# Normalisations applied by ScalarE, second experts' zeroing and packing moved into the attention, side steps placed anew

## The diff under test

VectorE no longer applies the norms: it computes only the shift, minus mean times inverse root, for the four tiles of a half sequence in one small operation (written over var_eps), and ScalarE applies scale and shift with one activation for each tile. The zeroing of the second experts' sorted rows and the packing of their weights leave the prologue for positions 1.35 to 13.65, in the attention of sequence 0; the first gather now waits for that zeroing, since both use the buffer y. All positions of the side steps, and some offsets within the attention, are other numbers.

```diff
--- before.py
+++ after.py
@@ -187,8 +187,8 @@
 
 
 
-KEY = dict(score=(-0.12, 0.25, 0.37, 0.75), values=(0.12,), sums=(0.49,), max=(0.42,),
-           take=(0.46, 0.8, 1.16, 1.6, 1.96), row=(-1.39, -0.76), ahead=(2.5,))
+KEY = dict(score=(-0.18, 0.01, 0.25, 0.39), values=(0.18,), sums=(0.55,), max=(0.73,),
+           take=(0.58, 1.04, 0.79, 1.66, 2.08), row=(-1.39, -1.01), ahead=(2,))
 
 
 def attention():
@@ -221,24 +221,25 @@
 
 
 
-AT = dict(gru0=(-47.1, -43.1), gru1=(-43, -39), norm0=(-41.5, -38.65), norm1=(-39, -37), next=(-38.95, -36.95),
-          route=(-37.35, -33.95), fetch=(-37.25, -36.05), scatter=(-34.25, -29.75), experts=(-29.9, -20),
-          gather=(-19.05, -16.25), second0=(-17.05, -15.55), second1=(-14.2, -13.1), qkv=(-15.95, -9.7),
-          heads=(-14.75, -6.85), ogate0=(1.35, 3.65), ogate1=(3.1, 5.1), third0=(29.75, 34), third1=(34.35, 36.75),
-          route2=(36.25, 38.75), scatter2=(37.85, 44.1), fetch2=(45.4, 46.7), experts2=(44.75, 56.75),
-          gather2=(58.15, 62.25), fourth0=(60.85, 63.5), fourth1=(63.35, 64.5))
-SECOND = dict(gru0=(-35, -30.65), gru1=(-29, -25), norm0=(-25.6, -22.35), norm1=(-18.45, -14.45), next=(-7, -5.45),
-              route=(-15, -12.35), fetch=(-7, -4.35), scatter=(-11.1, -9.2), experts=(-2.6, 10.4),
-              gather=(15.05, 15.55), second0=(15.35, 16.7), second1=(16.4, 17.65), qkv=(16.3, 23.3),
-              heads=(17.9, 24.5), ogate0=(35.75, 37.4), ogate1=(36.3, 39.05))
-FIRST = dict(banks=(-23, 0), row=(-1.85, -1.25), gru0=(-71.85, -65.65), norm0=(-61, -57.6), route0=(-58, -53.75),
-             dense0=(-56, -39.9), second0=(-39, -37.25), qkv0=(-36.45, -34.55), heads0=(-35.2, -31.2),
-             max0=(-27.65, -20.55), gru1=(-50.1, -45.1), norm1=(-42.25, -39.35), route1=(-38.7, -37.45),
-             dense1=(-39, -23), second1=(-23.25, -21.95), qkv1=(-21.15, -14.75), heads1=(-16.15, -11.5),
-             max1=(-10.65, -6.25), next=(-46.55, -38.95), pack=(-41.65, -4))
-LAST = dict(third0=(18.1, 20.7), route0=(20.6, 24.2), fetch0=(23.9, 27.15), dense0=(26.8, 34.15),
-            fourth0=(36.75, 37.95), third1=(33.45, 34.5), route1=(35.15, 36.55), fetch1=(33.85, 34.25),
-            dense1=(35.25, 40.5), fourth1=(45.3, 51.8))
+AT = dict(gru0=(-46.95, -43.2), gru1=(-43, -39.25), norm0=(-41.4, -38.65), norm1=(-38.75, -37), next=(-39.3, -37.05),
+          route=(-37.35, -34.05), fetch=(-37.6, -33.8), scatter=(-34, -30.25), experts=(-29.9, -20),
+          gather=(-19.15, -16.35), second0=(-17.05, -15.65), second1=(-15.9, -14.35), qkv=(-15.85, -9.95),
+          heads=(-14.75, -7.35), ogate0=(0.85, 3.15), ogate1=(4.1, 6.9), third0=(30.25, 34.15),
+          third1=(34.35, 36.75), route2=(36.25, 38.75), scatter2=(37.15, 45), fetch2=(43.15, 46.05),
+          experts2=(44.85, 56.85), gather2=(58.4, 62.4), fourth0=(61.9, 66.75), fourth1=(65.85, 68))
+SECOND = dict(gru0=(-34.9, -30.65), gru1=(-29, -24.75), norm0=(-25.75, -20.6), norm1=(-20.45, -16.55),
+              next=(-8.45, -7.15), route=(-17.1, -16.6), fetch=(-3.8, -0.95), scatter=(-14.35, -14.1),
+              experts=(-3.2, 10.25), gather=(13.6, 14), second0=(15.15, 16.5), second1=(15.7, 18.65),
+              qkv=(16.2, 21.95), heads=(17.4, 24.5), ogate0=(33.1, 34.05), ogate1=(33.65, 35.7))
+FIRST = dict(banks=(-18.35, 3.85), fetch0=(-73.9, -66.95), fetch1=(-50.25, -46.4), row=(-3.95, -2.95),
+             gru0=(-70.6, -62.15), norm0=(-63.15, -58.1), route0=(-57.5, -51.7), dense0=(-54.75, -39.55),
+             second0=(-39.5, -36), qkv0=(-36.45, -34.15), heads0=(-35.1, -30.1), max0=(-28.15, -15.8),
+             gru1=(-47.85, -43.85), norm1=(-41.25, -39.35), route1=(-38.9, -37.2), dense1=(-38.9, -22.9),
+             second1=(-22.05, -20.35), qkv1=(-19.65, -13.35), heads1=(-14.15, -8.35), max1=(-9, -3.7),
+             next=(-43.2, -37.35), pack0=(-43.05, -16.5), pack1=(1.35, 13.65))
+LAST = dict(third0=(18.1, 20.6), route0=(26.8, 31.4), fetch0=(20.15, 27.45), dense0=(32.55, 35.65),
+            fourth0=(40.05, 43.75), third1=(33.2, 34.5), route1=(34.35, 35.75), fetch1=(33.6, 34.3),
+            dense1=(36.85, 37.9), fourth1=(44.85, 51.05))
 
 
 def spaced(units, window, at=0, count=1, of=0):
@@ -255,15 +256,16 @@
         out += spaced(recurrence_steps(0, c), on("gru"))
         out += spaced([("norm_turn", 0, c), ("norm_stats", 0, c), ("norm_apply", 0, 0, c), ("dense_back", 0, 0, c),
                        ("logits", 0, 0, c)], on("norm"))
-        out += spaced(dense_fetches(0, 0, c, range(NW)), on("gru"))
+        out += spaced(dense_fetches(0, 0, c, range(NW)), on("fetch"))
         out += spaced(dense_route_steps(0, 0, c), on("route")) + spaced(dense_steps(0, 0, c), on("dense"))
         out += spaced(second_norm_steps(0, c)[1:], on("second"))
         for q in range(2):
             out += spaced(qkv_steps(0, 2 * c + q), on("qkv"), 0, 2, q) + spaced(head_steps(0, 2 * c + q), on("heads"), 0, 2, q)
         out += spaced([("max", 0, u) for u in range(c * MU // 2, (c + 1) * MU // 2)], on("max"))
     out += spaced([("next_x", 0)], FIRST["next"]) + [(FIRST["row"][0], ("row", 0, 0)), (FIRST["row"][1], ("place", 0, 0))]
-    return out + spaced([("zero", i, n) for i in range(2) for n in range(2)]
-                        + [("pack", i, n) for i in range(2) for n in range(3 + i)], FIRST["pack"])
+    for i in range(2):
+        out += spaced([("zero", i, n) for n in range(2)] + [("pack", i, n) for n in range(3 + i)], FIRST[f"pack{i}"])
+    return out
 
 
 def front(b):
@@ -319,7 +321,7 @@
 
 
 MAIN = ("scores", "values", "sums", "max", "row", "place", "take_out")
-LATER = dict(act=0, vec=0, pool=0, sp=4)
+LATER = dict(act=0, vec=0, pool=0, sp=4.4)
 LAGS = dict(vec=dict(up=0, evac=0), act=dict(up=0, evac=0))
 
 
@@ -432,7 +434,7 @@
 
         const_made, vec_const, pool_const = sem("const_made"), sem("vec_const"), sem("pool_const")
         gru_in, gru_scaled, small_in = sem("gru_in"), sem("gru_scaled"), sem("small_in")
-        names = [f"norm{i}_{x}" for i in range(4) for x in ("in", "var", "rstd", "done")]
+        names = [f"norm{i}_{x}" for i in range(4) for x in ("in", "var", "rstd", "shift", "done")]
         names += ["norm0_raw", "xT1_made", "xTr_made"]
         names += [f"route{i}_{x}" for i in range(2) for x in ("exp", "logit", "mask", "slots", "experts")]
         names += [f"{x}{i}" for i in range(2) for x in ("scattered", "up_act", "h_made", "zeroed", "packed", "dense_h", "evac_made")]
@@ -867,6 +869,16 @@
                             act.wait_ge(s["logits_mm"], n)
                         act.activation(xTr[:], got, ACT.Copy).then_inc(s["xTr_made"], 1)
 
+                def norm_apply(i, b, c):
+                    act.wait_ge(s[f"norm{i}_shift"], NC * b + c + 1)
+                    if i == 1 and b >= 2:
+                        act.wait_ge(s["back1_mm"], NC * (b - 2) + c + 1)
+                    of = xt_of(i // 2, b) if i % 2 == 0 or (i // 2, b) in DENSE else y[:, 0]
+                    for t in tile_range(c):
+                        to = xt1[:, b % 2, t] if i == 1 else of[:, t]
+                        last = act.activation(to, of[:, t], ACT.Identity, scale=rstd[i][:, t:t + 1], bias=var_eps[i][:, t:t + 1])
+                    last.then_inc(s[f"norm{i}_done"], 1)
+
                 def dense_back(i, b, c):
                     act.wait_ge(s["dense_back_mm"], done("dense_back", i, b, c))
                     act.activation(xT1[:, chunk(c)], ps[:, bank["dense_back", i, b, c]], ACT.Copy).then_inc(s["dense_xT_made"], 1)
@@ -1004,7 +1016,7 @@
                     act.dma_start(qT[3 * HD:3 * HD + 1, n % NQS].bitcast(F32), mrow[:, gc].bitcast(F32))\
                        .then_inc(s["mrow_placed"], 16)
 
-                own = dict(gate=gate, hidden=hidden, norm_turn=norm_turn, norm_back=norm_back, soft=soft, turn_xs=turn_xs, place=place, take_out=take_out,
+                own = dict(gate=gate, hidden=hidden, norm_turn=norm_turn, norm_apply=norm_apply, norm_back=norm_back, soft=soft, turn_xs=turn_xs, place=place, take_out=take_out,
                            dense_back=dense_back, dense_soft=dense_soft, dense_turn=dense_turn, dense_up=dense_up, up=up, evac=evac, qkv=qkv, ogate=ogate, stack=stack_, turn_heads=turn_heads, scores=scores)
                 for name, *which in order_of("act", placed):
                     if name in own:
@@ -1089,15 +1101,10 @@
                     spread(0, c, lambda t: xt0[:, t])
 
                 def norm_apply(i, b, c):
+                    cs = slice(TPC * c, TPC * (c + 1))
                     vec.wait_ge(s[f"norm{i}_rstd"], NC * b + c + 1)
-                    if i == 1 and b >= 2:
-                        vec.wait_ge(s["back1_mm"], NC * (b - 2) + c + 1)
-                    of = xt_of(i // 2, b) if i % 2 == 0 or (i // 2, b) in DENSE else y[:, 0]
-                    for t in tile_range(c):
-                        to = xt1[:, b % 2, t] if i == 1 else of[:, t]
```

(9 more changed lines are left out.)

## What the kernel has to compute

```python
def _layernorm(x, axis=-1, eps=1e-05):
    m = jnp.mean(x, axis=axis, keepdims=True)
    v = jnp.var(x, axis=axis, keepdims=True)
    return (x - m) / jnp.sqrt(v + eps)
...
    x = L0_attn_x                                  # (4, 1024, 128)
    x = _layernorm(x + _L0_attn_ref(...))          # two gated recurrent layers
    x = _layernorm(x + _L0_ffn_ref(...))           # 8 experts, the best 2 of each token, inner size 256
    x = _layernorm(x + _L1_attn_ref(...))          # attention, 8 heads of 32, 2 key heads
    x = _layernorm(x + _L1_ffn_ref(...))           # 8 experts, best 2, with biases
    return x
```

## Where the time went without the edit

| | |
|---|---|
| median of 3 runs | 1205.08 us (1205.05 to 1209.44) |
| the profiled execution, its own time | 1206.91 us |
| its span in the trace | 1205.0 us |
| TensorE matmul busy | 1067.0 us (89%) |
| VectorE busy | 837.6 us (70%) |
| ScalarE busy | 569.2 us (47%) |
| GpSimd busy | 270.5 us (22%) |
| chain that ended last, by engine | PE 58%, DVE 17%, issue 11%, POOL 7%, ACT 3%, DMA 3% |
| TensorE busy in 180 to 240 us | 35.22 of 60 us, granted clock 0.69 |
| TensorE busy in 240 to 300 us | 60.00 of 60 us, granted clock 1.00 |

### One profiled run, no edit

One profiled execution on the slowest core, in us unless ns is written; L12 is line 12 of the kernel. 1 busy time (PEld: TensorE's weight loads), 2 busy tenths in 40 slices (PEclk: granted clock), 3 DMA queues, 4 the chain that ended last, 5 costly groups with the idle time before them and its releaser, 6 DMA issues.

```text
span 1205.0 us, 18377 instructions
## 1 busy us (share of the span) xinstructions
PE 1067.0 (89%) x6234; PEld 623.8 (52%) x6234; DVE 837.6 (70%) x2177; ACT 569.2 (47%) x1188; POOL 270.5 (22%) x266
## 2 busy tenths in 40 slices
PE   2988864799889989998999899997999898999997
PEld 1555552566344445665556346664564443564565
DVE  4677975566797886776668987774757887564374
ACT  1336430354457544454566334454675344555532
POOL 2343314000400031225000560315004105002310
PEclk8899975799999999999899989999999898999999
DMA  4134403334100031555332142645331001445120
GB/s 122 40 106 151 146 17 110 100 109 115 41 3 1 18 101 58 148 160 154 96 82 65 34 131 71 174 136 162 94 102 47 23 1 53 136 127 138 51 69 28
DMA packets 96212, 106.07 MB, mean 88 GB/s; under 512 B 12400, under 2 KB 74744, under 8 KB 96120
## 3 DMA queue, kind: packets, MB, share of 16 engines
q1 hardware_dynamic: 89464, 92.18, 26.2%
q0 software_dynamic: 6144, 12.60, 3.5%
q10 hardware_dynamic: 512, 0.13, 0.1%
HBM read 84.29 MB, written 26.22 MB: 92 GB/s over the span
## 4 chain that ended last, share of the span: by engine, by line
PE 58%; DVE 17%; issue 11%; POOL 7%; ACT 3%; DMA 3%; SPq 0%; POOLq 0%; DVEq 0%; ACTq 0%
PE ps L769 8%; PE ps L798 8%; PE ps L809 7%; PE ps L716 7%; PE ps L785 6%; PE ps L727 5%; PE ps L661 4%; POOL y L1446 4%; DVE mpart L1338 4%; PE ps L753 3%; POOL xs_rows L1430 3%; PE ps L671 2%; DVE rden L1367 2%; PE ps L736 1%; DVE xt L1098 1%
## 5 line engine op out<-in xcount | busy, mean ns | idle before, releaser
L1338 DVE TENSOR_REDUCE mpart<-ps 128x1 f32<-128x512 f32 x512 | 346.3, 687 | 136.5 <-PE ps L769 132.9
L987 ACT ACTIVATE prob<-ps 128x512 f32<-128x512 f32 x512 | 286.7, 595 | 242.6 <-PE ps L785 240.8
L769 PE MATMUL ps<-kT,qT 96*128 96x512 f32 x512 | 246.3, 486 | 22.7 <-DVE mpart L1338 21.8
L785 PE MATMUL ps<-qT,kT 97*128 97x512 f32 x512 | 197.8, 441 | 1.6 <-DMA qT<-mrow 1.6
L769 PEld LDWEIGHTS ps<-kT,qT 96*128 96x128 f32 x512 | 100.1, 196 | 184.6 <-DVE mpart L1338 128.0
L1446 POOL DMA_INDIRECT y<-ys_rows,slot x96 | 92.6, 964 | 284.1 <-DMA ys_rows<-ys 148.4
L798 PE MATMUL ps<-prob,val 128*32 128x512 f32 x1024 | 140.5, 622 | 7.7 <-ACT prob L987 7.6
L809 PE MATMUL ps<-prob,twos 128*32 128x512 f32 x1024 | 137.8, 610 | 0.0
L1430 POOL DMA_INDIRECT xs_rows<-xt,slot x96 | 93.8, 977 | 196.1 <-DVE slot L1249 141.1
L716 PEld LDWEIGHTS ps<-xsT,w 128*128 128x128 f32 x828 | 111.4, 197 | 21.9 <-issue 13.7
L716 PE MATMUL ps<-xsT,w 128*128 128x128 f32 x828 | 115.6, 283 | 2.5 <-DMA w<-packed 1.0
(11 more groups left out here) (182 smaller groups left out, 1294.9 us busy)
## 6 DMA issues: line engine op xcount, KB each, us to landing
w<-packed SPq DMA_DIRECT2D x69, 384.0 KB, 3.9
w<-packed SPq DMA_DIRECT2D x69, 321.0 KB, 3.4
xs<-xs_rows SPq DMA_DIRECT2D x30, 256.0 KB, 4.1
ys_rows<-ys SPq DMA_DIRECT2D x30, 256.0 KB, 4.5
x_seq<-in_xT SPq DMA_DIRECT2D x4, 512.0 KB, 4.2
w<-in_up SPq DMA_DIRECT2D x16, 128.0 KB, 2.6
w<-in_gate_up SPq DMA_DIRECT2D x16, 128.0 KB, 2.8
w<-in_down SPq DMA_DIRECT2D x16, 128.0 KB, 3.2
```

The lines of the kernel that those rows point to most:

```text
L769: pe.matmul(ps[:, to], qT[0:3 * HD, (b * GCS + m // MU) % NQS, j, t % TPC * P:(t % TPC + 1) * P], kT[0:3 * HD, b % 2, g, chunk(c)], start= ...
L785: pe.matmul(ps[:, to], kT[:, b % 2, group_and_chunk(gc)[0], t * P:(t + 1) * P], qT[:, (b * GCS + gc) % NQS, j], start=True, stop=True).the ...
L987: act.activation(prob[n % NP][:, j], ps[:, bank["score", n * G + j]], ACT.Exp, scale=SCALE)\
L1338: vec.tensor_reduce(mpart[:, g, j, t, c:c + 1], ps[:, bank["max", b, m]], AX.X, ALU.max)\
```

## Measured

Change in run time: -1.3%.

The kernel after takes 1189.88 us (median of 4 runs, 1188.79 to 1198.52) beside 1207.26 us for the kernel before (four runs now, 1205.05 to 1210.28). The ratio is 0.9871, with a 95% interval of 0.9839 to 0.9903: 1.3% faster, about 16 us.

What follows compares the result with a forecast made beforehand. The prediction took TensorE to bound the kernel, busy 1067 of 1205 us, so gains come only where it stands still. It summed its terms to about 11 us off, 1194 us, 8 times in 10 between 1180 and 1207 us.

Steps and rivals of the forecast that it cites:

- The stall under the first scatter of sequence 1: Prologue, TensorE standing 20.4 us: 8 to 12 us of work moves under the scatter, some 3 us router wait; net 5 to 9 us.
- VectorE's relief: Norms off VectorE free about 36 us there, costing ScalarE about as much; TensorE waits less for maxima: 2 to 4 us faster.
- The hop from GpSimd by VectorE to ScalarE: In 32 norms, each gains a hop well under 1 us, few of which TensorE waits for: minus 1 us.
- The strongest way to the other side: Each half sequence: ScalarE waits for late shifts, holding exponentials, and new positions open equal stalls: 1213 us; slower given 0.12.
- Positions in the attention and the epilogue: Most attention stretches leave TensorE almost no idle time to win; epilogue's dense experts move behind the attention: no change.
- Zeroing and packing: DMA traffic leaves the prologue for a stretch where TensorE is fully busy: 0 to 2 us.

## Looking back

### Why the net was right and two of its terms were not

The main cause of the outcome: the new positions (with the moved zeroing and packing) made the kernel about 26 us faster; with them alone, the norms left on VectorE, it took 1183.07 us, 0.9783 of before. The move of the norms to ScalarE gave 7 to 11 us of that back. The forecast of 1194 us, with a range of 1180 to 1207, was met by 1189.88 us, but in part by luck: a gain put at nothing and a cost put far too low cancelled. (The forecast's terms add to 6 to 14 us, 10 us in the middle; it says about 11.)

- *The stall under the first scatter of sequence 1, forecast 5 to 9 us.* The mechanism was right. Before, TensorE stood 20.4 us for sequence 1's sorted rows, because after the scatter began it had only 9.5 us of maxima to do. Now 9.8 us of head transposes and projections lie there too and it waits 2.6 us, with 5.6 us for the router in front where 3 were forecast. With the old windows of sequence 1's norm, routing and scatter put back into the new kernel the wait was 11.4 us and the first eight units of attention ended 7.6 us later; the whole span was 5.7 us longer, though the intervals of the times overlap. All new positions of the prologue and of sequence 1, zeroing and packing included, brought 11.5 us with the norms on VectorE and the other positions as before.
- *VectorE's relief, forecast 2 to 4 us faster.* At the new positions the size was about right: with the norms moved to ScalarE, TensorE's wait for the maxima fell from 19.1 to 16.6 us, and its waits for all of VectorE's products but the normalised tiles by 4.6 us. At the old positions there was no relief: the wait for maxima stayed at 21.8 us. For the rest the forecast weighed busy time taken from VectorE against the idle share of ScalarE (47% busy), and not what stands behind the step in ScalarE's order. The Trainium skill, "Perfetto Trace Analysis", section "Optimizing Scalar/DVE Operations", says that offloading from VectorE to ScalarE may make sense if VectorE is saturated; here VectorE was 70% busy, and the move cost time at both sets of positions. ScalarE's work was undersized too: a tile took it 484 ns, not 372, and it was busy 48 us more, not about 36.
- *The hop from GpSimd by VectorE to ScalarE, forecast minus 1 us.* This is the term that was mis-sized, and by the most. With only the norms moved, at the old positions, the kernel took 1244.88 us, 36 us more than before, and ScalarE stood 85 us in all before shifts that were not ready, with the exponentials behind them. For 58.4 of the 85 us the norm's inverse root was not ready either: ScalarE, half idle, reached the step too early (VectorE had stood 11.5 us for the roots at the same positions). For the other 26.5 us the root was ready and the shift, 0.14 us of work, stood in VectorE's queue; the longest time ScalarE lost so was 6.8 us, with the root ready at 709.5 us and the shift run at 716.15 us, behind the router. Moving the applications later in ScalarE's order alone brought 22 of the 36 us back. The Trainium skill, "PSUM — Partial Sum Buffer", section "Engine vs sequencer instructions", calls the queues of ScalarE, VectorE and GpSimd strict FIFO; by that rule nothing passes a waiting step, and the trace agrees: no exponential ran between 707.1 and 717.9 us.
- *The strongest way to the other side, 1213 us.* It named this mechanism, ScalarE standing before a late shift and holding the exponentials, and gave it too small a price for the old positions (1244.88 us). The new positions of the attention and the epilogue defuse most of it. With them put back and the norms left on ScalarE the kernel took 1236.63 us; against that run, in the kernel after, ScalarE's waits for the shifts of the last norm fell from 26.1 to 5.8 us, and TensorE's for the exponentials from 20.3 to 1.5 us.
- *Positions in the attention and the epilogue, put at nothing.* This failed too, in the other direction. The premise was that most stretches inside the attention leave TensorE almost no idle time. That is true of stretches such as 240 to 300 us, but from 292 to 1152 us of the kernel before it stood 61.7 us in all. With all positions new and the norms on VectorE it stood 50.3 us between the same two points of the work. With VectorE's norms these positions were worth 8 to 15 us; with ScalarE's, 43 to 47 us, since they also had to undo the harm of the move.
- *Zeroing and packing, forecast 0 to 2 us.* Not measured apart from the prologue's positions.

So the two parts are no independent terms: the norms on ScalarE cost 36 us at the old positions and 7 to 11 us at the new, and the same tables are worth 43 to 47 us in one case and 8 to 15 us in the other.

### What to carry to other kernels

When work moves to an engine that runs in order, count neither its free share nor the duration of the new hop. Ask when the inputs of the moved step are ready against when the new engine reaches it, and what is queued behind it there: an engine with more free time reaches a step earlier, and stands before it longer (58 of 85 us here, where the old engine had stood 11.5 us). Then ask what is queued ahead of its producer on the producer's engine: an operation of 0.14 us held ScalarE for 6.8 us so. And when a change mixes a move and a new schedule, measure each alone: a good net can hide a part that is better left out.

### What the runs showed of the hardware

- One application of 128x128 from SBUF to SBUF with scale and bias by pointer takes ScalarE 484 ns where VectorE's tensor_scalar takes 347 ns; four in a row take 1.65 and 1.11 us, so both overlap a little from one to the next.
- The busy time of TensorE for the same matmuls is not fixed. With the norms alone moved its idle time rose by 20.6 us (from 138.0 to 158.6 us) and its busy time by 18.0 us (1067.0 to 1085.0 us), with the mean granted clock down from 0.948 to 0.931; busy time was nearly half of the loss in the span. With ScalarE's applications placed later busy time was 1071.1 us and the clock 0.942. This is no fixed rate: in the kernel after, idle time fell by 18.3 us and busy time stayed (1067.2 us, clock 0.951). How much of the 18.0 us is the lower clock and how much is less overlap of one matmul with the next was not taken apart.
- ScalarE does not pass a step that waits: between 707.1 and 717.9 us of the run with the norms alone moved it ran no exponential, and stood 9.27 us of this before one application.
